# One of 128 gathered row columns per turn moves from GpSimd's indirect DMA to single-row transfers on SyncE's queue

### What does this kernel compute?

```python
Q = conv1x1(x, Wq, bq); K = conv1x1(x, Wk, bk); V = conv1x1(x, Wv, bv)
off = conv1x1(Q, Wo, bo).reshape(B, R, 2, H, W)          # R = 4
rx = clip(gx + off[:, :, 0], 0, W - 1).astype(int32)
ry = clip(gy + off[:, :, 1], 0, H - 1).astype(int32)
flat = ry * W + rx                                       # 4 sampled pixels for each pixel
Kg, Vg = K at flat, V at flat
attn = sigmoid(einsum('bchw,bcrhw->brhw', Q, Kg) / sqrt(C))
out = einsum('brhw,bcrhw->bchw', attn, Vg)
x = x + out                                              # Q, K, V are of the normalised x
```

### What does the change do?

In the last of the eight groups of a turn, GpSimd fetches 15 columns and SyncE the sixteenth: 128 transfers of one 512-byte row each, whose row numbers it reads from SBUF into registers. The indices of this column are made early, in the turn's first slot, from a separate load of the group's pixels (`xe`), turned onto one partition by TensorE, and copied by ScalarE as integers to `idxt`. SyncE issues the rows in seven portions, in slots 1 to 7 of the turn. The last group of a turn gets a fifth row buffer of its own. SyncE also waits at the start of an image until its table is complete. `V` now lies in the memory of `xd`, to make room.

```diff
+LAST = TURN - 1
+HELPED = NG - 1
+EARLY = J - 1
+SPREAD = TURN - 1
+def buffer_of(u):
+    return RR if u == LAST else u % RR
+def buffer_uses(G, u):
+    v = buffer_of(u)
+    turns = (G - u) // TURN
+    return 2 * turns + u // RR + 1 if v < RR - 1 else turns + 1
+def cut(i):
+    return P * i // SPREAD
...
-        rows = sb("rows", [P, RR, NG, KV])
+        rows = sb("rows", [P, RR + 1, NG, KV])
...
+        def table_complete(eng, b):
+            stored = value(eng, 16 * (SEG // 2) * (b + 1))
+            lead(eng)
+            for k in range(2):
+                eng.wait_ge(kv_stored[k], stored)
+
+        def take_rows(eng, engine, which, landed, G, u, par):
+            if u == 0:
+                return
+            ready, used = value(eng, (G - u) // TURN + 1), value(eng, G - u)
+            lead(eng)
+            eng.wait_ge(idxt_ready, ready)
+            at_least(eng, pv_done, used)
+            _, picked = nc.values_load_multi_w_load_instructions(
+                idxt[which:which + 1, cut(u - 1):cut(u)], engines=[engine], min_val=0, max_val=H * W - 1,
+                skip_runtime_bounds_check_because="the positions are clamped to the image")
+            for k, pixel in enumerate(picked):
+                p = cut(u - 1) + k
+                eng.dma_start(rows[p:p + 1, RR, HELPED + which, :], tab[par][bass.ds(pixel, 1), :]).then_inc(landed, 16)
...
+            def load_early(G):
+                read = value(sp, G - TURN + 1)
+                lead(sp)
+                at_least(sp, qo_ready, read)
+                sp.dma_start(xe[0:C, :], x1[bass.ds(G + LAST, 1), :, :].rearrange("g c f -> c (g f)")
+                             ).then_inc(xe_loaded, 16)
...
                     load_x1(G + 2, (u + 2) % TURN)
+                    if (u + 2) % TURN == 0:
+                        load_early(G + 2)
...
                 def slot_a(s, u):
                     store_and_load(G0 + s, u)
                     load_planes(n, s, u, 0)
+                    help_gather(G0 + s, u)
...
-                for k in range(NG):
+                v = buffer_of(u)
+                for k in range(HELPED if u == LAST else NG):
                     nc.gpsimd.indirect_dma_start(
-                        out=rows[:, u % RR, k, :], out_offset=None, in_=tab[par],
+                        out=rows[:, v, k, :], out_offset=None, in_=tab[par],
                         in_offset=bass.IndirectOffsetOnAxis(ap=idx[:, u % RR, k:k + 1], axis=0),
...
+                if u == 0:
+                    loaded = value(pe, 2 * G + 16)
+                    lead(pe)
+                    pe.wait_ge(xe_loaded, loaded)
+                    last = mm_(off_early, xe[:, :].rearrange("c (p j) -> c j p", j=J)[:, EARLY, :], wqo[:, par, C:QO],
+                               start=True, stop=True)
+                if u == 1:
+                    ready = value(pe, (G - 1) // TURN + 1)
+                    lead(pe)
+                    pe.wait_ge(idxe_ready, ready)
+                    last = nc.tensor.transpose(idx_early, idxe[:, :], ident)
...
+            def early_front(G, s):
...
+                v_.tensor_tensor(pose[:, 0, :], off[:, :, 0], gridx[:, HELPED:NG], op=ALU.add).then_inc(early_step, 1)
+                v_.tensor_scalar(pose[:, 1, :], off[:, :, 1], gridy[:, bass.ds(s + LAST, 1)], None, op0=ALU.add)\
+                    .then_inc(early_step, 1)
...
+                v_.scalar_tensor_tensor(out=idxe[:, :], in0=poser[:, 1, :], scalar=float(W), in1=poser[:, 0, :],
+                                        op0=ALU.mult, op1=ALU.add).then_inc(idxe_ready, 1)
...
             def attend(G, u):
-                v = u % RR
+                v = buffer_of(u)
                 for k in range(2):
-                    dve.wait_ge(gathered[v][k], 16 * (NG // 2) * uses(G, u, RR))
+                    columns = (HELPED if u == LAST else NG) - NG // 2 if k else NG // 2
+                    dve.wait_ge(gathered[v][k], 16 * columns * buffer_uses(G, u))
+                if u == LAST:
+                    dve.wait_ge(rows_from_sp, 16 * P * ((G - LAST) // TURN + 1))
...
+                if u == 1:
+                    at_least(act, rows_from_sp, 16 * P * ((G - 1) // TURN))
+                    copy(idxt[:, :], idx_early).then_inc(idxt_ready, 1)
```

More of the change, by code:

```diff
@@ L67 @@
 C_GY = C_GX + NG
-C_GM = C_GY + GROUPS + 1
+C_GM = C_GY + GROUPS + TURN
 C_END = C_GM + P
@@ L97, in shape_constants @@
     t[:, C_GX:C_GX + NG] = np.repeat(px % W, R, axis=1)
-    s = np.arange(GROUPS + 1) % GROUPS
-    t[:, C_GY:C_GY + GROUPS + 1] = (GP // W) * s[None, :] + (J * p // W)[:, None]
+    s = np.arange(GROUPS + TURN) % GROUPS
+    t[:, C_GY:C_GY + GROUPS + TURN] = (GP // W) * s[None, :] + (J * p // W)[:, None]
     c = np.arange(C)
@@ L203, in spectral_conv_and_sampled_attention @@
         above = sb("above", [P, 2, NG])
-        rows = sb("rows", [P, RR, NG, KV])
+        rows = sb("rows", [P, RR + 1, NG, KV])
+        xe = sb("xe", [C + 1, GP])
+        pose = sb("pose", [P, 2, 1])
+        posei = sb("posei", [P, 2, 1], I32)
+        poser = sb("poser", [P, 2, 1])
+        abovee = sb("abovee", [P, 2, 1])
+        idxe = sb("idxe", [P, 1])
+        idxt = sb("idxt", [1, P], I32)
         prod = sb("prod", [P, NG, C])
@@ L215, in spectral_conv_and_sampled_attention @@
         ofs = sb("ofs", [C, 2, MODES])
-        V = sb("V", [MODES, C, 2, MODES])
         Vs = sb("Vs", [2 * MODES, 2, KH])
@@ L219, in spectral_conv_and_sampled_attention @@
         xd = sb("xd", [C + 1, 2, 4, GP])
+        V = xd[0:MODES, :, :, :].rearrange("m a g f -> m (a g f)").rearrange("m (o h k) -> m o h k", o=C, h=2)
         kvs = sb("kvs", [P, 2, 4, J * KV])
@@ L242, in spectral_conv_and_sampled_attention @@
         ps_m = bank("ps_m")
+        off_early = ps_qo[0][:, J * QO:J * QO + 2 * R]
+        idx_early = ps_qo[1][0:1, J * QO:J * QO + P]
         ps_a = bank("ps_a")
@@ L259, in spectral_conv_and_sampled_attention @@
         idx_ready = sem("idx_ready")
-        gathered = [sems(f"gathered{u}_", 2) for u in range(RR)]
+        gathered = [sems(f"gathered{u}_", 2) for u in range(RR + 1)]
+        xe_loaded = sem("xe_loaded")
+        early_step = sem("early_step")
+        idxe_ready = sem("idxe_ready")
+        idxt_ready = sem("idxt_ready")
+        rows_from_sp = sem("rows_from_sp")
         prod_done = sem("prod_done")
@@ L378, in _ @@
             load_x1(0, 0)
+            load_early(0)
             load_x1(1, 1)
@@ L384, in batch, with help_gather @@
                 G0 = GROUPS * b
+                table_complete(sp, b)
+                def help_gather(G, u):
+                    take_rows(sp, mybir.EngineType.SP, 0, rows_from_sp, G, u, par)
                 if isinstance(b, int) and b == B - 1:
@@ L397, in slot_b @@
                     load_mixing(n, s, u)
+                    help_gather(G0 + SEG + s, u)
                 def slot_c(s, u):
@@ L401, in slot_c @@
                     load_planes(n, s, u, 1)
+                    help_gather(G0 + 2 * SEG + s, u)
                 def slot_d(s, u):
@@ L407, in slot_d @@
                     load_groups(n, s, u)
+                    help_gather(G0 + 3 * SEG + s, u)
                 slots(sp, slot_a, first=isinstance(b, int) and b == 0)
@@ L428, in gather @@
                 at_least(pool, pv_done, used)
-                for k in range(NG):
+                v = buffer_of(u)
+                for k in range(HELPED if u == LAST else NG):
                     nc.gpsimd.indirect_dma_start(
-                        out=rows[:, u % RR, k, :], out_offset=None, in_=tab[par],
+                        out=rows[:, v, k, :], out_offset=None, in_=tab[par],
                         in_offset=bass.IndirectOffsetOnAxis(ap=idx[:, u % RR, k:k + 1], axis=0),
-                    ).then_inc(gathered[u % RR][k * 2 // NG], 16)
+                    ).then_inc(gathered[v][k * 2 // NG], 16)
             def batch(b, par):
[L437 to L440, removed]
+                table_complete(pool, b)
                 slots(pool, lambda s, u: gather(GROUPS * b + s, u, par),
@@ L583, in _ @@
             pe.wait_ge(weights_loaded, 16 * 8)
-            pe.wait_ge(memsets_done, 10)
+            pe.wait_ge(memsets_done, 11)
             for i in range(3):
@@ L662, in _ @@
             v_.memset(xd[C:C + 1, :, :, :], 1.0).then_inc(memsets_done, 1)
+            v_.memset(xe[C:C + 1, :], 1.0).then_inc(memsets_done, 1)
             v_.memset(norm[C:C + 1, 0:C], 0.0).then_inc(memsets_done, 1)
@@ L669, in _ @@
             v_.memset(Vs[:, :, :], 0.0).then_inc(memsets_done, 1)
-            dve.wait_ge(memsets_done, 10)
+            dve.wait_ge(memsets_done, 11)
             dve.wait_ge(consts_loaded, 16)
@@ L786, in front @@
                                         op0=ALU.mult, op1=ALU.add).then_inc(idx_ready, 1)
+                if u == 0:
+                    early_front(G, s)
+            def early_front(G, s):
+                off = off_early.rearrange("p (r a) -> p r a", a=2)[:, R - 1:R, :]
```

(32 more changed lines are left out.)

### What does the profiler show before the change?

The page is one execution under the profiler, slowest core; times in us unless marked ns, Lnnn a source line. Parts: engine busy times, 40 slices in busy tenths (PEclk is TensorE's granted clock), DMA queues, the critical chain, the costliest instruction groups (busy, mean ns, idle before and its releaser), DMA issues.

```text
span 21237.4 us, 180338 instructions
## 1 busy us (share of the span) xinstructions
PE 8676.1 (41%) x46214; PEld 7904.3 (37%) x46214; DVE 9322.9 (44%) x15602; ACT 2224.4 (10%) x6515; POOL 15463.8 (73%) x16388
## 2 busy tenths in 40 slices
PE   8635353443534434353443534435353443511111
PEld 8634253442534334243343524335243342411111
DVE  2244544445444444444444454444544445433433
ACT  1100010001100011000110001100011000100000
POOL 0477777777777777777777777777777777777777
PEclk9555555555555555555555555555555555555555
DMA  6445453444535444354443534445453454522222
GB/s 162 147 104 114 117 145 106 109 115 124 143 96 115 114 127 140 92 118 115 133 129 97 119 114 137 120 103 114 118 142 110 106 115 120 146 76 66 65 66 63
DMA packets 2122777, 2422.53 MB, mean 114 GB/s; under 512 B 1368592, under 2 KB 1368592, under 8 KB 2122384
## 3 DMA queue, kind: packets, MB, share of 16 engines
q0 software_dynamic: 524288, 1074.79, 20.1%
q1 hardware_dynamic: 1426064, 940.34, 18.9%
q10 hardware_dynamic: 172032, 402.69, 5.0%
HBM read 1879.67 MB, written 536.87 MB: 114 GB/s over the span
## 4 chain that ended last, share of the span: by engine, by line
POOL 72%; issue 23%; PE 3%; POOLq 1%; DVE 1%; DMA 0%; ACT 0%; SPq 0%; DVEq 0%; ACTq 0%
POOL rows L430 72%; PE ps_b L540 1%; PE ps_b L485 1%; PE ps_b L463 1%; POOLq L148 0%; DMA rows<-kv_rows,idx 0%; POOLq L155 0%; PE ps_b L523 0%; DVE prod L794 0%; DVE score L798 0%; DVE prod L800 0%; DMA x<-x1o 0%; PE ps_b L472 0%; DVE x1o L702 0%; ACT T1s L871 0%
## 5 line engine op out<-in xcount | busy, mean ns | idle before, releaser
L430 POOL DMA_INDIRECT rows<-kv_rows,idx x16384 | 15463.6, 944 | 5760.7 <-issue 4990.9
L578 PE MATMUL ps_y<-cst,ysum 128*64 128x128 f32 x4096 | 1058.1, 414 | 12215.0 <-issue 6992.4
L794 DVE TENSOR_TENSOR prod<-rows,ps_a 128x1024 f32<-128x1024 f32 x1024 | 1250.4, 1221 | 9915.7 <-DMA rows<-kv_rows,idx 6858.8
L578 PEld LDWEIGHTS ps_y<-cst,ysum 128*64 128x64 f32 x4096 | 551.0, 158 | 12462.5 <-issue 12387.5
L568 PE MATMUL ps_qo<-wqo,xg 65*128 65x72 f32 x8192 | 2118.2, 437 | 12.5 <-ACT wqo L871 7.2
L568 PEld LDWEIGHTS ps_qo<-wqo,xg 65*128 65x128 f32 x8192 | 2002.5, 328 | 169.7 <-issue 158.7
L540 PE MATMUL ps_b<-wkv,xd 65*128 65x128 f32 x8192 | 1953.5, 440 | 1.1 <-DMA xd<-x 1.1
L803 DVE TENSOR_REDUCE ysum<-prod 128x256 f32<-128x1024 f32 x1024 | 1929.9, 1885 | 35.0
L540 PEld LDWEIGHTS ps_b<-wkv,xd 65*128 65x128 f32 x8192 | 1934.4, 330 | 9.5 <-DMA xd<-x 1.3
L485 PE MATMUL ps_b<-xds,wm 128*64 128x2 f32 x16384 | 1843.8, 249 | 0.1
L485 PEld LDWEIGHTS ps_b<-xds,wm 128*64 128x64 f32 x16384 | 1822.9, 203 | 49.5 <-issue 49.5
(11 more groups left out here) (75 smaller groups left out, 4450.5 us busy)
## 6 DMA issues: line engine op xcount, KB each, us to landing
xa<-in_x SPq DMA_DIRECT2D x512, 512.0 KB, 4.1
wm<-in_L_conv_weights SPq DMA_DIRECT2D x256, 1024.0 KB
kv_rows<-kvs ACTq DMA_DIRECT2D x256, 1024.0 KB
rows<-kv_rows,idx POOLq DMA_INDIRECT x16384
x<-x1o ACTq DMA_DIRECT2D x256, 512.0 KB, 2.8
xg<-x SPq DMA_DIRECT2D x1024, 128.0 KB, 3.1
xd<-x SPq DMA_DIRECT2D x256, 512.0 KB, 5.4
out_x<-xg SPq DMA_DIRECT2D x1024, 128.0 KB
```

The lines of the kernel that those rows point to most:

```text
L430: nc.gpsimd.indirect_dma_start(out=rows[:, u % RR, k, :], out_offset=None, in_=tab[par], in_offset=bass.IndirectOffsetOnAxis(ap=idx[:, u % ...
L578: last = nc.tensor.transpose(ps_y[0:C, P * j:P * (j + 1)], ysum[:, j, :], ident)
L794: v_.tensor_tensor(prod[:, :, :].rearrange("p (j r) c -> p j r c", j=J), rows[:, v, :, 0:C].rearrange("p (j r) c -> p j r c", j=J), q_px, ...
```

### What were the times without the change?

| what | value |
|---|---|
| median of three runs | 21275.8 us |
| profiled execution: own time, span | 21239.17 us, 21237.4 us |
| GpSimd (POOL) busy | 15463.8 us (73%) |
| VectorE (DVE) busy | 9322.9 us (44%) |
| TensorE matmuls (PE) busy | 8676.1 us (41%) |
| ScalarE (ACT) busy | 2224.4 us (10%) |
| chain that ended last | POOL 72%, issue 23%, PE 3% |
| granted TensorE clock | 0.512 |

### What was expected?

The prediction took GpSimd's gather queue to bound the kernel, with VectorE's and SyncE's added work hidden: 21275.8 us less 160 us (128 gathers at 1.249 us) gives 21116 us, range 21070 to 21400 us.

### Did it help?

Run time went down by 0.7%.

The changed kernel took 21118.53 us (21117.47 to 21119.62) against 21276.72 us before; ratio 0.993, 95% interval 0.9913 to 0.9947. That is 158 us faster, 0.74%, where 21116 us was forecast.

The account below looks back on a forecast made before the run.

Parts of the forecast that it names:

- GpSimd bounds the kernel: GpSimd's queue, first gather to last: 16384 gathers at about 1.249 us each; removing 128 saves 160 us.
- the sum: GpSimd's gather queue: 128 removed gathers times 1.249 us (944 ns plus 0.305 us of issue) give 160 us.
- VectorE's eight small operations: VectorE, one group per turn: eight operations of about 0.2 us, 1.6 us, absorbed by 5 to 6 us idle before attention.
- SyncE needs 0.6 to 0.9 us for a row: SyncE's row transfers: 0.6 to 0.9 us each, estimated from issue spacings, fitting with little room.
- A row may cost SyncE about 1.0 us: SyncE's limit per row: some 154 us a turn, less about 19 us other issues and 3 us landing, for 128 rows.
- 4 until the start, 19 for the other issues, 3 for landing: SyncE's turn outside the rows: start early in first group, about 19 us for seven slots' loads and stores, 3 us landing.
- the 2.7 us for the other issues of a slot: SyncE's other loads and stores: three issues, 2.7 us a slot, about 19 us over seven slots.
- The other side: SyncE at 1.2 us a row: turn about 176 us against GpSimd's 158.6, end near 23400 us; slower given 0.23.
- The prediction's own sum: Whole span before the change: 768 us of start plus 16384 gathers times 1.249 us give 21232 us.

### Why was the prediction right?

The main cause of the outcome: GpSimd's gather queue sets the time from its first gather to its last, and 128 of its 16384 gathers left it, 944 ns and 0.305 us of issue each, 160 us in all. Measured were 158 us.

- *GpSimd bounds the kernel, so a removed gather is worth its full period.* Right. In the changed kernel the chain that ended last is still 72% gathers and 23% issue between them. With all the added work in place but the sixteenth column given back to GpSimd, the kernel took 21238.84 us beside 21237.75 us before: the whole gain is in the 128 gathers. With the column taken away and no rows fetched in its place it took 21077 to 21080 us in three executions, and the changed kernel with all its rows 21078.87 us: the new transfers are hidden. With like gathers on both sides the difference is 157.8 us (21236.69 to 21078.87 us, gathers of 944 ns) and about 158 us (21276.72 to 21118.53 us, where the changed kernel's gathers take 947 ns), against 160 us from the sum.
- *VectorE's eight small operations go into its idle time.* Right, and sized well: 1.47 us where 1.6 us was forecast; the idle time before the attention product behind them was 3.07 us, where the product before had 6.28 us, and did not reach zero.
- *SyncE needs 0.6 to 0.9 us for a row.* Right, at the low end: 0.42 us of issue and 0.215 us of register load at the median, 0.64 us. The Trainium skill, in "Runtime: NRT & Kernel Launch", section "Instruction fetch mechanics", puts a register load at about 200 ns a register even in bulk. The trace, of loads from SBUF, agrees at the median, 3934 ns for 18.3 registers on average or 215 ns each, but its shortest loads take 1.6 us, 0.09 us a register.
- *A row may cost SyncE about 1.0 us before SyncE sets the time.* Mis-sized, though the outcome did not hang on it. With each row issued twice the row cost about 0.73 + 0.215 = 0.95 us, which is under that bound, and yet the time rose to 21621 us, 163 us a turn instead of 159, with SyncE's issues 56% of the chain. In that turn 163 - 128 x 0.95 = 41 us are not rows; with three issues for each row (1.03 us, and 0.215 for the register) it is 199.7 - 128 x 1.245 = 40 us. I had allowed 26 us (4 until the start, 19 for the other issues, 3 for landing). With 40 us the bound lies at (158.6 - 40) / 128 = 0.93 us. The trace with two issues for each row shows two places where more time passes than was allowed; how the 14 us divide between them was not worked out. From the last row of a turn to the first of the next 24 us pass in one turn, where 4 and 3 us were allowed beside the other issues of two slots, 5.4 us: the last group's attention waits there for more than the rows, 13.25 us for a chain through TensorE and ScalarE that starts at a load of SyncE's own that was issued late. And the 2.7 us for the other issues of a slot were read where input planes are loaded: where the mixing weights of the spectral convolution are loaded, two issues alone take 6.57 us, and the turn takes 179.2 us instead of 153.2. The kernel before shows these long issues already:

```profile
9276.64 5.60 SPq L338 DMA_DIRECT2D wm<-in_L_conv_weights  x2
```

When SyncE is late, its loads of the groups' pixels come late too, and TensorE waits for them (6588 us in all with three issues a row).
- *The other side: at 1.2 us a row the kernel ends near 23400 us.* The mechanism is real and the price was set too low, by the same missing time: with each row issued three times, about 1.25 us a row, the kernel took 26329 us, where that sum (4 + 19 + 128 times 1.25 us a turn) gives about 24200. It did not occur because a row costs 0.64 us.

That the forecast of 21116 us fell within 3 us of the 21118.53 us measured is in part luck. The prediction's own sum gave 21232 us for the whole span from gathers of 944 ns, but the 160 us were taken from a median of 21275.8 us, 44 us more, and that difference was passed over. The first executions of the changed kernel happened to be long ones as well, with gathers of 947 ns in the one profiled. With gathers of 944 ns it took 21078.87 us, 37 us under the forecast and 9 us inside its range; the gain, 158 us, was the same.

One reading of the profiles alone would have misled: the gathers of the changed kernel's profile take 946 ns on average where the kernel before had 944, 37 us in all, as if the new transfers disturbed them. The same kernel run again had them at 944 ns with every row in flight, and a kernel that fetched no rows had them at 946 ns on average. What sets the length of the gathers in an execution stays open.

### What carries over to other kernels?

Where one queue's fixed period is the whole span, the gain from moving one piece of its work away is that piece's period, provided the engine that takes it has time in the loop that closes around the result. Size that room from the engine's own waits over a full turn, and include the other loads on its queue that must not come late: here 43 us of waits in the trace stood beside 37 us of room by experiment. Size it in each stage and not on average: with the longest other loads on the queue the room was only about 21 us, an estimate from one turn with each row issued twice. Moving a further column to the same queue would not fit: 128 x 0.64 = 82 us against 37 us, an estimate that no run here tried.

### What did the runs show of the hardware?

A single-row transfer with its address in a register costs SyncE's queue about 0.42 us in a run of rows, of which the transfer instruction is 219 ns; a second one from the same register costs 0.32 us, a third 0.3 us. Loading 18 or 19 registers from SBUF took it 3934 ns at the median and 1562 ns at the least. Single-row transfers from SyncE's queue, 16384 of them in the span, did not lengthen GpSimd's indirect gathers (944 ns with them in one execution, 947 ns without them in another). The gathers themselves have two lengths, 944 and 947 ns (median). Within an execution the length keeps: in eight stretches of the span the mean was 943 to 944 ns throughout in the profile of before, and 945 to 946 ns in that of after. Between executions of the same program it differs; over 16000 gathers this is 40 us, a quarter of the effect that was to be measured.
